# Half of the prediction's product ahead of U, and a beta moved from the correction to an inverse on GpSimd

## The diff under test

The prediction is made in two parts: its product with S is issued ahead of U, and its product with U behind U, into the same two banks; their order among the banks changes with it. The second gate's beta, by which VectorE multiplied the rows of BR, is multiplied on GpSimd into the columns of the transposed `inv_r` as its blocks are filled: the four diagonal blocks in the pass that copied them, and the two lower ones in place after ScalarE's copy of X1. TensorE waits for the last of these before W.

```diff
-    jobs += two("Z") + two("X") + two("U") + two("PR") + two("SU") + two("NS") * front + two("O") + [("SD", "")]
+    jobs += two("Z") + two("X") + two("PR") + two("U") + two("SU") + two("NS") * front + two("O") + [("SD", "")]
...
-                signalled += kind != "O"
+                signalled += kind not in ("O", "PR")
...
+                PR = [begin(n, "PR0"), begin(n, "PR1")]
+                four(PR, odd_unit, [(lambda r, u: t.pq[r, 0, u, :], of(t.S))], last=False, whole=True)
                 pe.wait_ge(t.sem["B_ready"], n + 1)
                 wait_emptied(pe, t, o, n, "X0")
                 pe.wait_ge(t.sem["inv_s_ready"], n + 1)
                 crossed(n, "U", [(of(t.inv[0]), of(t.B))])
                 wait_emptied(pe, t, o, n, "U1")
-                crossed(n, "PR", [(lambda r, u: t.pq[r, 0, u, :], of(t.S)),
-                                  (lambda r, u: t.pqT[r, u, 0, :], of(t.U))])
+                for ins in four(PR, odd_unit, [(lambda r, u: t.pqT[r, u, 0, :], of(t.U))], first=False, whole=True):
+                    ins.then_inc(t.sem["PR_done"], 1)
...
-                wait_emptied(pe, t, o, n, "X1")
                 pe.wait_ge(t.sem["inv_r_ready"], n + 1)
                 pe.wait_ge(t.sem["BR_ready"], 2 * n + 2)
                 crossed(n, "W", [(of(t.inv[1]), of(t.BR))])
...
-                    ps = mm(n, f"PR{h}")
+                    dve.wait_ge(t.sem["PR_done"], 2 * n + h + 1)
+                    ps = o.bank(t, n, f"PR{h}")
...
-                    link(nc.vector.tensor_tensor(r, r, rest, ALU.subtract))
-                    nc.vector.tensor_tensor(r, r, bc(t.beta[n % 2][:, 1, h:16:2], C), ALU.mult).then_inc(t.sem["BR_ready"], 1)
+                    nc.vector.tensor_tensor(r, r, rest, ALU.subtract).then_inc(t.sem["BR_ready"], 1)
...
-                    ins = nc.gpsimd.tensor_copy(t.inv[1][r, :, Q * (q % 2):Q * (q % 2) + Q], t.N[r, 16:32, :])
+                    ins = nc.gpsimd.tensor_tensor(t.inv[1][r, :, Q * (q % 2):Q * (q % 2) + Q], t.N[r, 16:32, :],
+                                                  bc(t.beta[n % 2][r, 1, :], Q), ALU.mult)
+                ins.then_inc(t.sem["inv_r_begun"], 1)
+                wait_emptied(pool, t, o, n, "X1")
+                pool.wait_ge(t.sem["inv_r_begun"], n + 1)
+                for j in range(2):
+                    r = slice(C * j, C * j + Q)
+                    ins = nc.gpsimd.tensor_tensor(t.inv[1][r, :, Q:2 * Q], t.inv[1][r, :, Q:2 * Q],
+                                                  bc(t.beta[n % 2][r, 1, :], Q), ALU.mult)
                 ins.then_inc(t.sem["inv_r_ready"], 1)
```

More of the change, by code:

```diff
@@ L163, in alloc_shared @@
              "coef_ready", "act_diag", "pool_diag", "restart_ready", "queries_made",
-             "N_ready", "T_ready", "inv_s_ready", "inv_r_ready", "B_ready", "BR_ready", "O_begun", "O_done",
+             "N_ready", "T_ready", "inv_s_ready", "inv_r_begun", "inv_r_ready", "B_ready", "BR_ready", "PR_done", "O_begun", "O_done",
              "scan_done", "log_ready", "dec_ready", "plus_made", "states_ready", "pool_link", "xf_ready",
```

## The computation

```
pred = einsum('bhji,bhj->bhi', S, kn)
r = clip(v_t - pred, -1, 1)
S = a_t[..., None] * S
kp = einsum('bhd,bhde->bhe', kn, S)
S = S + b_t * kn (outer) (v_t - kp)
o = einsum('bhji,bhj->bhi', S, q_t)
R = aR_t[..., None] * R
kpR = einsum('bhd,bhde->bhe', kn, R)
R = R + g_t * kn (outer) (r - kpR)
o = o + einsum('bhji,bhj->bhi', R, q_t)
```

## Where the time went without the edit

| | before |
|---|---|
| median of three executions | 3484.47 us |
| profiled execution | 3481.59 us |
| its span | 3479.8 us |
| TensorE matmul busy | 2906.5 us (84%) |
| VectorE busy | 2644.2 us (76%) |
| ScalarE busy | 1948.5 us (56%) |
| GpSimd busy | 1229.9 us (35%) |
| mean granted clock of TensorE | 0.889 |
| copies of N to inv_r, 128 | 136.4 us, 1065 ns each |

### Its profile

How to read it: one execution, slowest core, us unless ns; L and a number is a source line. 1 busy time by engine, 2 the same in 40 slices (tenths; PEclk the granted TensorE clock), 3 DMA queues, 4 the chain that set the end, 5 groups by cost and what they waited for, 6 DMA issues and landing times. The chain is left out here.

```text
span 3479.8 us, 135741 instructions
## 1 busy us (share of the span) xinstructions
PE 2906.5 (84%) x56922; PEld 2571.7 (74%) x56922; DVE 2644.2 (76%) x6931; ACT 1948.5 (56%) x5132; POOL 1229.9 (35%) x1001
## 2 busy tenths in 40 slices
PE   4888888888888888889988888888855998889980
PEld 4888887878888887878888887888744776667760
DVE  3899988999998988998898989898952444444444
ACT  3555665665555655665555665565523555655550
POOL 3122322222222323222222322222222666666664
PEclk8998888899999889988898889898877999999995
DMA  3211111111111111111111111111147777767766
GB/s 122 78 54 41 35 38 41 38 38 42 38 35 36 40 35 40 42 38 41 39 35 35 41 35 39 43 35 36 44 154 242 116 115 113 114 108 115 115 107 210
DMA packets 193480, 240.15 MB, mean 69 GB/s; under 512 B 26738, under 2 KB 171251, under 8 KB 192115
## 3 DMA queue, kind: packets, MB, share of 16 engines
q1 hardware_dynamic: 132896, 151.22, 14.4%
q0 software_dynamic: 58368, 75.80, 13.7%
q10 hardware_dynamic: 1618, 4.46, 0.3%
HBM read 96.17 MB, written 135.20 MB: 66 GB/s over the span
## 5 line engine op out<-in xcount | busy, mean ns | idle before, releaser
L391 POOL DMA_INDIRECT table<-xrow,place_i x256 | 280.4, 1095 | 764.0 <-DVE BR L866 237.8
L1475 PE MATMUL bank<-w,route 128*128 x2560 | 370.8, 288 | 35.7 <-issue 12.2
L1105 POOL COPY inv_r<-N 32x512 f32<-32x512 f32 x128 | 136.4, 1065 | 736.5 <-DVE N L842 732.5
L1475 PEld LDWEIGHTS bank<-w,route 128*128 128x128 f32 x2560 | 311.9, 192 | 104.2 <-issue 101.2
L457 DVE TENSOR_TENSOR tri<-tri,step 128x58 f32<-128x58 f32 (+13 forms) x896 | 305.5, 341 | 30.8
L456 DVE TENSOR_TENSOR step<-tri 128x58 f32<-128x58 f32 (+13 forms) x896 | 301.7, 337 | 26.4
L1490 PE MATMUL bank<-w,seen 128*128 x640 | 215.0, 418 | 52.5 <-DVE y L1563 10.2
L1551 DVE COPY to_row<-shared 128x1 int32<-128x1 int32 x228 | 35.1, 154 | 269.1 <-DMA acc<-sh_h,to_row 43.3
L1082 POOL COPY T<-L_s 32x512 f32<-32x512 f32 x64 | 38.7, 605 | 359.5 <-DVE L_s L778 358.2
L1490 PEld LDWEIGHTS bank<-w,seen 128*128 128x128 f32 x640 | 95.8, 189 | 89.2 <-issue 83.8
L589 PE MATMUL bank<-B,kT_r 64*64 64x64 f32 x2048 | 110.4, 300 | 61.4 <-DVE S L883 61.4
(11 more groups left out here) (306 smaller groups left out, 8864.7 us busy)
## 6 DMA issues: line engine op xcount, KB each, us to landing
table<-blank SPq DMA_DIRECT2D x320, 129.0 KB
shared<-table SPq DMA_DIRECT2D x228, 129.0 KB
w<-in_wpack_dram SPq DMA_DIRECT2D x16, 1540.0 KB
xrow<-table SPq DMA_DIRECT2D x92, 129.0 KB
sum<-acc SPq DMA_DIRECT2D x16, 512.0 KB
acc<-blank SPq DMA_DIRECT2D x33, 128.0 KB, 2.6
x_rows<-y SPq DMA_DIRECT2D x64, 64.0 KB
x_res<-in_x_dram SPq DMA_DIRECT2D x64, 64.0 KB
```

Of the source, the lines that this page charges most:

```text
L391: nc.gpsimd.indirect_dma_start(out=table, out_offset=bass.IndirectOffsetOnAxis(ap=t.place8_i[:, k:k + 1], axis=0), in_=row[:, :], in_offse ...
L1105: ins = nc.gpsimd.tensor_copy(t.inv[1][r, :, Q * (q % 2):Q * (q % 2) + Q], t.N[r, 16:32, :])
L1475: mm = nc.tensor.matmul(ps[:, begin:begin + n], t.xT_slot[i % 3][:, P * kt:P * kt + P], weights(i, 257 * kt + begin, n), start=(kt == 0), ...
```

## Expected

The prediction took the arrival of the key norms at VectorE as the bound. VectorE's multiplications, TensorE's reordering and GpSimd's work counted 0 us each, and the clock 11 us less, giving 3473 us, range 3432 to 3506.

## Timing with the edit

Change in run time: -0.91%.

The kernel after takes 3449.77 us (median of six executions, 3444.47 to 3457.44) where the kernel before takes 3482.36 us (median of six, 3476.64 to 3487.13). The ratio is 0.9909, with a 95% interval of 0.9893 to 0.9925: about 32 us less.

A forecast was written before the change was run, and what follows sets the result against it.

The forecast's parts named there:

- faster by over 0.3%: Whole kernel: the change shortens its time by more than 0.3%; chance 0.44, against 0.32 within 0.3% and 0.24 slower.
- strongest way to the other side: TensorE after the wait for U: 1.6 us less work, clock rises later against the norms; 0.8 us a chunk, 3509 us.
- VectorE's two products with beta: VectorE ahead of its wait for key norms: removing two 0.69 us multiplications, 1.4 us a chunk, only lengthens the wait; 0 us.
- GpSimd's added work: GpSimd: four copies become products and two more are added; 7.3 us more, done near 1063 before use at 1075.33; 0 us.
- The two lower blocks: GpSimd: two added products by the row coefficients, at about 1.95 us each (3.89 us for two).
- the clock's gain: TensorE's prediction and update: an earlier full clock saves 0.3 to 0.4 us on average, 31 times, 11 us less.
- the number of chunks: TensorE around the wait for U: the full clock was expected to come earlier in only part of the chunks.
- the gain at the norms: ScalarE before the norms: later U delays its decays, but it was idle 3.44 us, limiting the gain to about 1.7 us.
- the time of the norms: VectorE's wait for key norms, 28 times, 42.6 us in all, 1.5 us each: what counts is when they arrive.

## Looking back

### Why the time fell, and where the prediction was right and wrong

**The main cause is TensorE's clock.** Moving half of the prediction's matmuls ahead of U makes the unbroken work ahead of TensorE's 1.1 us wait for U longer by about 1.7 us, and in 15 of 27 chunks the granted clock then rises to 1.00 before that wait ends; before, it did so in none. (The chunks are the third to the 29th of the profiled executions; that of the kernel after is its fastest.) In the kernel before TensorE stops for U some 9 us after VectorE's N, and the clock comes back 12.5 us after N at the earliest; in those 15 chunks it comes back between 8.6 and 10.0 us, ahead of the stop. They take 76.64 us. The 11 in which it stays at 0.50 (1.2 GHz) until 13 us after N, the low chunks, take 78.30, and the 20 low ones of the kernel before take 78.46. The same instructions in the same order, in two classes that differ in the clock, account for the gain: 15 chunks with 1.8 us each are 27 us of the 31.6 us that all 27 gained. The engine that gains is VectorE, whose instructions fill most of a chunk: in the 15 chunks it no longer waits for the prediction (2.1 us in a low chunk of the kernel before) and waits 0.3 us for the norms in place of 1.7.

**The forecast of the time** was 3473 us, 3432 to 3506, faster by over 0.3% as the likeliest side. The measured 3449.77 us lies in the range and on that side, but the gain, 32.6 us, was three times the 11 us expected. The range left out the forecast's own strongest way to the other side, 3509 us.

**VectorE's two products with beta, 1.4 us a chunk, were put at nothing, since they lie ahead of a wait for the key norms.** That was right: with beta on GpSimd alone the kernel took 3474.0 us where the kernel before took 3473.7 on the same chip (ratio 1.0002), and with the order on TensorE alone 3447.1 on that chip, the whole gain (0.9913). What the forecast lacked is the cost of the move to VectorE itself. Its instructions slow down while GpSimd multiplies: two products of 64 columns went from 225 to 997 and 885 ns, the scan from 2592 to 2856 ns. So the routing ends 2.6 us later after N (14.5 in place of 11.9 us), and the correction ends at 18.3 us, hardly earlier than with the products still on VectorE (18.4 us with the order alone). The time saved by the move was spent by it; both sides lay ahead of the wait. With beta on GpSimd alone VectorE's wait for the norms grew from 42.6 to 56.4 us and its wait for the prediction shrank from 53.3 to 2.2, as VectorE itself came later.

**GpSimd's added work, put at 7.3 us and off the path,** was 5.7 us and off the path: the four blocks take 1974 ns each in place of 1065, the two lower ones 1.04 us each, and the second inverse is finished 10.7 us after N, while the product that needs it starts at 22.9 us. The two lower blocks had been put at about 1.95 us each and took half of it: 1.95 us was the price of a product of GpSimd beside VectorE's scans, as the 3.89 us for its two products into L_s in the kernel before had it. In the kernel after these two stand behind the scans, beside small instructions of VectorE, and take 2.04 us together.

**The term of the forecast that was too small is the clock's gain.** The mechanism was as stated, that the longer unbroken work lets the full clock come earlier in part of the chunks. Its size was put at 0.3 to 0.4 us a chunk, 11 us in all. It is 1.8 us in each chunk that has it, and 15 of 27 have it, about 1.0 us on average. Two terms were too small. The first is the number of chunks: 0.3 to 0.4 us on average, at 1.7 us at most in a chunk, stands for about a fifth of them. The second is the gain at the norms in such a chunk, limited to about 1.7 us from ScalarE's idle time of 3.44 us less the delay of U. It is 2.3 us: the clock rises while U itself still runs, so that U shortens too (2.01 to 1.58 us in two neighbouring chunks) and ends only 1.05 us later than in the low chunks of the kernel before (10.03 against 8.98 us after N).

**What the forecast did not have at all is the rest of the chunk.** It took the time of the norms for the whole account. The 2.3 us there became 1.8 us for the chunk, and how much is kept goes with the clock further on: of the 15 chunks, the 8 with less than 4 us of half clock later than 20 us after N take 75.9 us and the 7 others 77.5, with the norms at 19.3 us in both. In 7 chunks of the kernel before the norms came 1.6 us earlier than in the low ones and nothing was gained (78.70 us), with 9.8 us of half clock behind them in place of 4.1. That the update of R gets a higher clock too (0.56 before, 0.76 after) isn't what brings the gain: VectorE waited for it 2.5 us in all before, and with the order alone 7 of 27 chunks have the early clock and take 76.27 us with a clock of only 0.61 over that update. Why the clock falls back sooner in some chunks than in others stays open.

**The way to the other side, a clock that rises later against the norms (0.8 us a chunk, 3509 us), did not happen.** In the chunks with the low clock the state update ends at 16.46 us after N, against 16.62 before. That a longer stretch pays is shown most plainly by repeating the moved product behind U: with 64 more instructions in each chunk the kernel took 3481.05 us, only 7 us more than the kernel before on that chip (3473.7), with a granted clock of 0.898 to 0.913 against 0.881 to 0.885.

**Two rivals fell.** Issuing the product with S as one block, but still behind U, took 3472.94 us against 3473.7 (ratio 0.9996), so the grouping is not the cause. Nor is the new order of the banks: the low chunks of the kernel after have it and gain 0.16 us. Freeing ScalarE when U ends, in the kernel before, took 3486.83 us against 3485.65 (1.0006), so the shorter emptying of U is not one either.

The Trainium skill, page "TensorE: Matmul & The Clock Gate", section "Part 1: The HAM clock gate", says that "the default state is throttled, and activity releases the throttle". The traces agree: in a chunk of the kernel before the clock was 0.50 over U and the prediction, ahead of which TensorE had stopped for 1.26 us and several shorter times, and unbroken work brought it back to 1.00. The same section says that the point at which it happens varies from run to run. Here it varied within one execution: neighbouring chunks, the same in their instructions, took 78.45 and 75.50 us.

Left open is how much the move of beta adds to or takes from the order's gain. The two ratios, 0.9909 for the full change and 0.9913 for the order alone, can't be told apart.

### What to carry to other kernels

Where TensorE stops again and again for about a microsecond and its clock is at half around the stop, look for work that needs nothing of what is waited for, and put it ahead of the stop: the work takes no more time in sum, and the unbroken stretch may bring back the full clock for what follows. Judge it by the granted clock of each stretch and by sorting the repeats of a loop into those with the low and the high clock, not by counts of instructions. An early return of the clock is kept only where the clock stays up for the rest of the repeat. Before moving elementwise work from VectorE to GpSimd, look at which two-input instructions of VectorE will run beside it, since they can lose what the move saves.

### What the runs showed of the hardware that was not expected

- Useless work ahead of a stop can be nearly free: with the prediction's product with S issued ahead of U and again behind it, 64 more matmul instructions in each of 32 chunks, the kernel took 7 us more than the kernel before (3481.05 against 3473.7 us, ratio 1.0021), and the mean clock rose from 0.883 to about 0.906. Against the kernel with the order alone (3447.1 us) the same instructions cost 34 us.
- Two of VectorE's small products with two SBUF operands took up to 4.4 times as long beside GpSimd's products (225 to 997 ns), while the maximum over 64 columns, with one input, did not change. The lines below, of the kernel after and then of the kernel before, are the two groups, which stand close together in the routing. Not all instructions with one input were spared: the comparison of 64 columns between them went from 195 to 357 ns.

```profile
L336 DVE MAX8 groups<-route 128x8 f32<-128x64 f32 x28 | 6.4, 228 | 1.0
L339 DVE TENSOR_TENSOR route<-route 128x64 f32<-128x64 f32 x28 | 27.9, 997 | 1.0
```

```profile
L336 DVE MAX8 groups<-route 128x8 f32<-128x64 f32 x28 | 6.4, 228 | 1.0
L339 DVE TENSOR_TENSOR route<-route 128x64 f32<-128x64 f32 x28 | 6.3, 225 | 1.0
```

The Trainium skill, page "SBUF — State Buffer", section "SBUF: two separate sides", says that VectorE's instructions with two SBUF inputs and GpSimd's that read SBUF take the shared pair of ports by turns, each for the whole instruction. The rows above agree: 997 ns is about the 225 ns of the product behind most of a GpSimd instruction of 1.02 us, and the maximum, with one input, stays at 228 ns.
